# Two layers of graph attention: the loop over pairs of graphs in each layer is written out

### What does this kernel compute?

```python
h = relu(layernorm(x))                       # layer 0
s = (h@Wq+bq)(h@Wk+bk)^T / sqrt(32) + beta*adj   # per graph and head, 512 x 512
s = where(adj > 0, s, -9e15)
x = x + softmax(s) @ (h@Wv+bv)
h = relu(layernorm(x))                       # layer 1
s = (h@Wq.T)(h@Wk.T)^T / sqrt(384) + 2*adj
s = where(any(s != 0, row), s, -inf)
x = x + nan_to_num(softmax(s)) @ (h@Wv.T+bv) @ Wo.T + bo
```

### Which lines change?

All sixteen graphs of a layer are emitted one behind the other in every engine's stream. There is no loop and no loop register; every wait in the written-out part compares with a constant. Operations, tiles, buffers, their order on each engine and the semaphores' values are as before.

```diff
         def walk(eng, head, job):
 
             head(Graph(0))
-            job(Graph(0), range(STEPS))
-            job(Graph(1), range(STEPS))
-            with eng.Fori(0, (B - 4) // 2) as i:
-                job(Graph(2, i), range(STEPS))
-                job(Graph(3, i), range(STEPS))
-            job(Graph(B - 2), range(STEPS))
-            job(Graph(B - 1), range(STEPS))
+            for c in range(B):
+                job(Graph(c), range(STEPS))
             job(Graph(B), range(tail))
```

### What did one profiled run look like?

One profiled execution on the slowest core, in us unless ns is written; L12 is line 12 of the kernel. 1 busy time (PEld: TensorE's weight loads), 2 busy tenths in 40 slices (PEclk: granted clock), 3 DMA queues, 4 the chain that ended last, 5 costly groups with the idle time before them and its releaser, 6 DMA issues.

```text
span 2571.2 us, 59402 instructions
## 1 busy us (share of the span) xinstructions
PE 2380.3 (93%) x15168; PEld 1689.9 (66%) x15168; DVE 1922.2 (75%) x4968; ACT 1988.1 (77%) x4648; POOL 1564.1 (61%) x2014
## 2 busy tenths in 40 slices
PE   6999999898998989999599999999999999999998
PEld 5666666665666666666366776766767667676775
DVE  5887777686776778777377777777777777777776
ACT  5888878687887878888378877887778777778775
POOL 6233343333343423341289888898888888888886
PEclk9999999998999999999799999999999999999999
DMA  5443434343434344332532434234342344433422
GB/s 150 103 125 106 102 102 128 104 104 104 99 104 125 107 104 128 105 97 75 153 83 73 123 104 129 74 84 123 106 129 73 82 121 112 121 80 82 127 76 62
DMA packets 168918, 269.33 MB, mean 105 GB/s; under 512 B 26192, under 2 KB 78416, under 8 KB 168528
## 3 DMA queue, kind: packets, MB, share of 16 engines
q1 hardware_dynamic: 168528, 264.87, 39.3%
HBM read 88.61 MB, written 25.17 MB: 44 GB/s over the span
## 4 chain that ended last, share of the span: by engine, by line
PE 31%; POOL 10%; issue 5%; ACT 3%; DVE 2%; POOLq 0%; SPq 0%; DVEq 0%; DMA 0%; ACTq 0%
PE m_ps L825 11%; PE t_ps L926 9%; PE o_ps L880 5%; POOL halves L504 5%; PE s_ps L909 4%; POOL halves L499 4%; ACT probs L622 1%; POOL x L481 1%; DVE masked L809 1%; DVE pt L791 1%; PE m_ps L863 0%; ACT ht_hi L548 0%; SPq L376 0%; PE m_ps L836 0%; PE m_ps L841 0%
## 5 line engine op out<-in xcount | busy, mean ns | idle before, releaser
L809 DVE CUSTOM_DVE_ANT_0 masked<-s_ps,bias 128x512 f32<-128x512 f32 x1536 | 1048.7, 686 | 318.5 <-PE s_ps L909 274.6
L622 ACT ACTIVATE probs<-masked,neg_max 128x512 f32<-128x512 f32 x1536 | 1106.7, 721 | 204.9 <-DVE neg_max L809 183.0
L926 PEld LDWEIGHTS t_ps<-ident,probs 128*128 128x128 f32 x6144 | 719.1, 141 | 596.2 <-ACT probs L622 255.6
L926 PE MATMUL t_ps<-ident,probs 128*128 128x128 f32 x6144 | 967.5, 280 | 106.7 <-ACT probs L622 74.8
L610 ACT ACTIVATE pt<-t_ps 128x512 f32<-128x512 f32 x896 | 533.3, 595 | 281.1 <-PE t_ps L926 232.5
L909 PE MATMUL s_ps<-qk_stack 96*128 96x512 f32 x1536 | 671.2, 437 | 41.3 <-issue 24.3
L499 POOL TENSOR_TENSOR halves<-masked 128x256 f32<-128x256 f32 x768 | 547.0, 734 | 133.3 <-DVE neg_max L809 87.4
L504 POOL TENSOR_TENSOR halves<-halves 128x512 f32<-128x512 f32 (+2 forms) x576 | 476.1, 827 | 45.2
L791 DVE COPY pt<-t_ps 128x512 f32<-128x512 f32 x640 | 438.5, 685 | 69.3 <-PE t_ps L926 51.9
L880 PE MATMUL o_ps<-pt,v_sb 128*32 128x512 f32 x3072 | 411.3, 609 | 1.7 <-issue 1.7
L490 POOL TENSOR_TENSOR x<-x,update 128x512 f32<-128x512 f32 x48 | 61.3, 1277 | 561.1 <-DVE update L760 561.1
(11 more groups left out here) (76 smaller groups left out, 2916.4 us busy)
## 6 DMA issues: line engine op xcount, KB each, us to landing
qk_stack<-qk_parts SPq DMA_DIRECT2D x1152, 128.0 KB, 2.4
bias<-in_adj_dram SPq DMA_DIRECT2D x32, 1024.0 KB, 7.6
x_next<-in_x_dram SPq DMA_DIRECT2D x64, 192.0 KB, 3.1
x<-in_x_dram SPq DMA_DIRECT2D x64, 192.0 KB, 2.8
between_dram<-x SPq DMA_DIRECT2D x64, 192.0 KB, 1.9
x_next<-between_dram SPq DMA_DIRECT2D x64, 192.0 KB, 2.5
x<-between_dram SPq DMA_DIRECT2D x64, 192.0 KB, 2.9
out_dram<-x SPq DMA_DIRECT2D x64, 192.0 KB, 2.8
```

The costliest lines, as they stand in the source:

```text
L622: nc.scalar.activation(probs[:, n % 4, :], masked[:, n % 4, :], ACT.Exp, bias=neg_max[:, g.slot(), u, t:t + 1], scale=-1.0, accum_out=sums ...
L809: nc.vector.tensor_tensor_reduce(out=masked[:, n % 4, :], in0=s_ps[:, n % 2, :], in1=bias[:, g.slot(), t, :], scale=negate, scalar=BIG, op ...
L926: last = nc.tensor.transpose(t_ps[:, n % T_BANKS, c * P:(c + 1) * P], probs[:, n % 4, c * P:(c + 1) * P], ident[:])
```

### How fast was the old version?

| what | value |
|---|---|
| time, median of 3 runs (lowest, highest) | 2567.99 us (2564.72, 2577.13) |
| the profiled execution: its own time; span | 2573.06 us; 2571.2 us |
| mean granted TensorE clock | 0.979 |
| TensorE matmul busy | 2380.3 us, 93% |
| VectorE busy | 1922.2 us, 75% |
| ScalarE busy | 1988.1 us, 77% |
| GpSimd busy | 1564.1 us, 61% |
| instructions | 59402 |
| instruction traffic, two DMA queues | 154 packets, 2.52 MB; 236 packets, 1.93 MB |

### What happened to the run time?

Run time went down by 2.4%.

With all sixteen graphs of each layer written out the kernel takes 2507.96 us (median; 2507.0 to 2508.81), against 2567.1 us before on the same chip: a ratio of 0.9763, 95% interval 0.9742 to 0.9783. The profiled execution has a span of 2506.1 us where it was 2571.2.

The account below looks back on a forecast made before the run. TensorE was taken to bound both layers. From 2568 us, 42 us of layer 0's returns and 21 us of layer 1's came off, giving 2505; with a few microseconds for other waits the forecast was 2508 us, range 2490 to 2530.

Parts of the forecast that it names:

- other waits: Allowance on top of the 2505 us sum: a few microseconds may stay in other waits, so 2508 us was said.
- TensorE-bound, so a stop of TensorE is lost time: Both layers: TensorE bounds them, as most windows of 6 us show it busy throughout.
- Layer 0: 42 us lost in five returns, 8.4 us each: Layer 0's loop: nine graphs with five returns took 690 us instead of 648, so 42 us, 8.4 a return.
- Layer 1: 21 us lost in five returns, 4.2 us each: Layer 1's loop: eleven graphs with five returns took 890 us against 869 at 79 a graph, so 21 us.
- Waits on register values cost nothing that ends a graph later: Loop graphs: in layer 0 they and written-out graphs both repeat at 72 us, so register-valued waits cost nothing.
- The lost time lies on TensorE's path: Both layers' returns: all lost time is on TensorE's path, since written-out stretches run at full rate right after.
- The rival: a longer stream could stop at each graph's border: Each layer's 15 graph borders: ten more stops a layer, 8.4 and 4.2 us each, 2694 us; slower by over 0.5%: 0.03.

### Why was the prediction right, and where a step missed?

The prediction was 2508 us with 2490 to 2530, and the kernel takes 2507.96 us. That the two agree to 0.04 us is luck: the sum gave 2505 us, 3 us were put on for other waits, and the stretches it was read from were placed to 6 us only. The main cause of the gain is that the ten far returns of the loops are gone: at each, engines stood until instructions had been fetched again. With eight of the ten removed (six graphs a turn in place of two) and the register-valued waits kept, the time fell from 2570.8 to 2528.4 us.

- *TensorE-bound, so a stop of TensorE is lost time.* Right. In the written-out kernel nine graphs of layer 0 take 648 us, with no stop at the places of the returns.
- *Layer 0: 42 us lost in five returns, 8.4 us each.* Right in size: fourteen graphs became 40.5 us shorter, from 1049.6 to 1009.1 us.
- *Layer 1: 21 us lost in five returns, 4.2 us each.* Right in sum, 21.4 us, and wrong in what it is made of. A graph of the loop without a return took 79.5 us before and takes 78.7 written out. Over twelve graphs the 0.8 us make about 9 us, and for five returns some 12 us are left, 2.5 us each.
- *Waits on register values cost nothing that ends a graph later.* This is the step that failed. It was read in layer 0, where a graph inside a turn takes 71.9 us against 71.7 to 72.5 us written out, and carried over to layer 1 without a look there. The repeating short dips of TensorE, from which the prediction took a graph's time, were placed to 6 us only; 79 us was taken for a written-out graph, and all that the loop's graphs had above it went into the returns' account. With one return a layer in place of five and register waits kept, layer 1's loop graphs still took 79.4 us. Where in a graph the 0.8 us arise is not shown. These are the rows of TensorE's weight loads for the transposes in one loop graph of layer 1 before (1765.4 to 1844.8 us), in the same graph after (1715.7 to 1794.4 us), and in a loop graph without a return with TensorE alone written out (1606.8 to 1686.5 us):

```profile
L926 PEld LDWEIGHTS t_ps<-ident,probs 128*128 128x128 f32 x192 | 22.3, 140 | 18.1 <-issue 8.0 <-ACT pt L610 3.4 <-ACT probs L622 2.5
```

```profile
L921 PEld LDWEIGHTS t_ps<-ident,probs 128*128 128x128 f32 x192 | 22.4, 140 | 17.3 <-ACT probs L617 13.4 <-issue 1.2
```

```profile
L930 PEld LDWEIGHTS t_ps<-ident,probs 128*128 128x128 f32 x192 | 22.3, 140 | 18.2 <-ACT probs L626 14.2 <-issue 1.4
```

  Before, the weight loads started late with nothing shown to wait for ("issue", 8.0 us); written out, they wait for ScalarE's exponentials instead, and their idle time falls only from 18.1 to 17.3 us. With TensorE alone written out "issue" is gone as well, and yet the graph took 79.7 us. So the "issue" rows by themselves are not the price.
- *The lost time lies on TensorE's path.* It does, but not because TensorE itself returns. With TensorE alone written out and the other engines in the loop nothing was gained, 2574.3 us: TensorE then waited 7.8 us for VectorE, which stood 7.6 us with nothing else to wait for, while six blocks were fetched, none of them for TensorE. With TensorE alone in the loop the kernel took 2557.1 us, so all but some 10 to 14 us of the loss was still there. The stops of the engines lie side by side, so all streams have to be written out.
- *The rival: a longer stream could stop at each graph's border.* It doesn't. Written-out graphs of layer 1 follow each other every 78.7 us without such a stop, and the written-out program moved 282 instruction packets where the loop moved 390. By the Trainium skill, "Runtime: NRT & Kernel Launch", section "Instruction fetch mechanics", the next block is fetched while the current one runs, and a far branch breaks this. The trace agrees: very short loops put at the same places in the written-out kernel took 2509.6 us, and moved one packet more than without them.

That a return stops an engine for the fetch is shown by four things together: very short loops, which return over one wait, are free; returns over two graphs bring extra instruction packets; the stopped engine waits for nothing else that the profile shows; and packets and stops go together by engine (with TensorE alone in the loop two blocks for TensorE, and none for the others, were fetched at the first return, and TensorE stopped twice, 3.5 and 2.2 us). That TensorE restarts at a granted clock of 0.50, which is 1.2 GHz, after such a stop (326 to 332 us before; 1.00 there in the written-out kernel), is a consequence; its share of the cost was not separated.

### What carries over to other kernels?

Look in the trace for stops on several engines at the same place of each turn of a loop, with "issue" as the releaser, and take one landmark operation per turn to measure them: graphs with and without a return give the price of a return, and graphs of the loop beside written-out ones give that of the register work. Write out all engines' streams or none, since one looping engine holds the others; where the code is too long for that, fewer and longer turns give most of it (one return a layer in place of five gave 42 of 63 us, though by the graphs' times 38.0 us in layer 0 and only 4.4 us in layer 1). Measure the price of register-valued waits in each stage for itself: they cost 0.8 us a graph in one layer and nearly nothing in the other.

### What did the runs show of the hardware?

- A return over two graphs fetched instructions anew (eight blocks in the 16 us around it, against three at a border of graphs without a return), and one over a single wait did not (one block in 16 us). TensorE's queue moved blocks of 16 KB (129 packets, 2.11 MB), the other engines' blocks of 8 KB (153 packets, 1.25 MB).
- The price of a return is not a constant: about 8 us a return in layer 0 and 2.5 us in layer 1 before, but 86.2 - 79.4 = 6.8 us for the single return of layer 1 with six graphs a turn. In layer 0 before, the return falls together with a burst of loads (DMA share 0.66 from 320 to 326 us; 0.28 from 1584 to 1590 us at layer 1's first return). Whether the fetches wait behind those loads was not tried and stays open.
- Layer 0 gives some 5 us back, by an estimate. Fourteen of its graphs take 1009.1 us in after, and 14 times 71.7, the time of the shorter ones there, would be 1003.8. The waits of ScalarE from 60 to 1150 us (total, times, longest), before and after:

```profile
ACT pt L610 <- issue: 32.9, 5, 7.3
...
ACT qk_parts L564 <- DMA qk_stack<-qk_parts: 1.0, 4, 0.4
```

```profile
ACT qk_parts L559 <- DMA qk_stack<-qk_parts: 4.6, 5, 1.6
```

  The five stops at the returns, 32.9 us, are gone. In their place ScalarE waits 4.6 us, where it was 1.0, for the stacking transfers to have read the buffer it writes. Why these land later now, and whether this is what makes some graphs longer, was not tried.
